# Weight set-up of a 64-sequence tower: from a block ahead of the step list into the list itself

**Profile.** The page is one execution under the profiler, slowest core; times in us unless marked ns, Lnnn a source line. Parts: engine busy times, 40 slices in busy tenths (PEclk is TensorE's granted clock), DMA queues, the critical chain, the costliest instruction groups (busy, mean ns, idle before and its releaser), DMA issues.

```text
span 2236.8 us, 52352 instructions
## 1 busy us (share of the span) xinstructions
PE 2095.8 (94%) x18981; PEld 1818.4 (81%) x18981; DVE 1749.4 (78%) x4027; ACT 1434.8 (64%) x3251; POOL 1302.1 (58%) x1577
## 2 busy tenths in 40 slices
PE   3489999999999999999999999998897999999998
PEld 2378888888888888888888888887786888898887
DVE  3476678998889988899889898887787666665787
ACT  3377877677776777776777767766532555454565
POOL 0366556666566665666666666554313666664775
PEclk7699999999999999999999999999898999999999
DMA  6661023232232322323323323243255565744776
GB/s 181 187 176 29 16 72 82 81 119 86 87 85 81 113 92 86 86 81 101 104 77 90 86 79 121 70 121 132 100 167 174 177 205 170 231 121 119 219 218 183
DMA packets 240318, 268.92 MB, mean 120 GB/s; under 512 B 127296, under 2 KB 168192, under 8 KB 240064
## 3 DMA queue, kind: packets, MB, share of 16 engines
q1 hardware_dynamic: 203184, 183.06, 27.1%
q0 software_dynamic: 32400, 81.06, 12.6%
q10 hardware_dynamic: 4480, 1.46, 0.4%
HBM read 137.55 MB, written 138.15 MB: 123 GB/s over the span
## 4 chain that ended last, share of the span: by engine, by line
PE 35%; DVE 10%; DMA 7%; issue 6%; POOL 3%; ACT 2%; SPq 0%; DVEq 0%; POOLq 0%; ACTq 0%
PE bank L1225 12%; PE bank L907 7%; DMA xs_by_expert<-arena,SIDX 4%; PE bank L957 4%; PE bank L1313 3%; PE bank L1382 2%; DMA arena<-xs_by_expert,ridx 2%; PE bank L1359 2%; POOL xs_by_expert L1700 2%; DVE arena L1795 1%; PE bank L1292 1%; PE bank L916 1%; DMA arena<-x_pairs 1%; DVE arena L1746 1%; PE bank L1430 1%
## 5 line engine op out<-in xcount | busy, mean ns | idle before, releaser
L1527 ACT ACTIVATE arena<-bank,bupc 128x256 f32<-128x256 f32 (+1 forms) x1024 | 403.9, 523 | 27.9 <-PE bank L1225 27.6
L1225 PE MATMUL bank<-arena,Wup 128*128 128x256 f16 x3072 | 375.6, 274 | 10.7 <-DVE arena L1832 5.6
L1313 PE MATMUL bank<-Wdn,arena 128*128 128x256 f16 x3072 | 366.8, 273 | 3.0 <-DVE arena L1795 2.9
L1225 PEld LDWEIGHTS bank<-arena,Wup 128*128 128x128 f16 x3072 | 297.3, 98 | 59.5 <-issue 12.5
L1313 PEld LDWEIGHTS bank<-Wdn,arena 128*128 128x128 f16 x3072 | 297.6, 98 | 38.9 <-DVE arena L1795 4.2
L907 PE MATMUL bank<-arena 128*128 128x256 f16 x2760 | 321.9, 274 | 5.3 <-DMA arena<-x_pairs 4.3
L907 PEld LDWEIGHTS bank<-arena 128*128 128x128 f16 x2760 | 269.7, 98 | 39.5 <-DMA arena<-x_pairs 6.6
L1652 POOL TENSOR_TENSOR arena<-arena,gb 128x512 f32<-128x512 f32 x128 | 167.8, 1318 | 194.2 <-ACT arena L1470 193.4
L1795 DVE TENSOR_TENSOR arena<-arena 128x512 f16<-128x512 f32 x256 | 248.5, 976 | 19.6 <-ACT arena L1527 17.9
L1700 POOL DMA_INDIRECT xs_by_expert<-arena,SIDX x128 | 126.9, 991 | 166.4 <-issue 131.3
L1662 POOL DMA_INDIRECT arena<-in_L_tok_emb,idx x64 | 66.9, 1045 | 205.0 <-DVE arena L1759 142.1
(11 more groups left out here) (226 smaller groups left out, 4695.8 us busy)
## 6 DMA issues: line engine op xcount, KB each, us to landing
xs_by_expert<-zero SPq DMA_DIRECT2D x32, 2048.0 KB, 9.4
y_by_slot<-arena SPq DMA_DIRECT2D x71, 256.0 KB, 2.4
h_rows<-arena SPq DMA_DIRECT2D x32, 256.0 KB, 2.5
x_pairs<-arena SPq DMA_DIRECT2D x32, 256.0 KB, 2.0
arena<-x_pairs SPq DMA_DIRECT2D x32, 256.0 KB, 4.6
arena<-h_rows SPq DMA_DIRECT2D x32, 256.0 KB, 5.0
out<-arena SPq DMA_DIRECT2D x32, 256.0 KB, 2.8
expert_weights<-arena SPq DMA_DIRECT2D x10, 768.0 KB, 4.6
```

The source lines that it names most:

```text
L1225: i = pe.matmul(dst, lhs, rhs, start=(n == 0), stop=(n == len(pairs) - 1))
L1313: i = pe.matmul(ps(g, n)[:, j * D:(j + 1) * D], xa[:, k, j * P:(j + 1) * P], wa[:, k], start=q + j + k + p == 0, stop=q == 3 and j == G - ...
L1527: i = act.activation(dst[:, m], ps(g, n)[:, m * GT:(m + 1) * GT], ACT.Relu, scale=IWS, bias=bupc[:, l, 2 * q + m:2 * q + m + 1])
```

**Old kernel.**

| | before |
|---|---|
| time, median of 3 runs (lowest to highest) | 2238.52 us (2236.17 to 2246.99) |
| the profiled execution's own time / span | 2238.86 / 2236.8 us |
| TensorE matmul (PE) busy | 2095.8 us, 94% of the span |
| VectorE (DVE) busy | 1749.4 us, 78% |
| ScalarE (ACT) busy | 1434.8 us, 64% |
| GpSimd (POOL) busy | 1302.1 us, 58% |
| mean granted TensorE clock | 0.975 of full speed |
| moved by DMA | 268.92 MB, mean 120 GB/s |

**Task.**

```python
h = emb[x] + pos[:Tx][None, :, :]
for l in range(2):
    residual = h
    q, k, v = h @ wq[l], h @ wk[l], h @ wv[l]
    attn = softmax(where(causal, q @ k.T * inv_sqrt_d, -inf))
    h = _layer_norm(residual + (attn @ v) @ wo[l], ga[l], ba[l])
    m = relu(h @ wup[l] + bup[l]) @ wdown[l] + bdown[l]
    h = _layer_norm(h + m, gm[l], bm[l])
h = h + gated_slot_attention(_layernorm(h), norm_weight, w_q, w_k, w_v, w_f, gnorm_weight, w_o)
scores = softmax(layernorm(h) @ router_w)             # 8 experts, the best two of each token
y[e] = (silu(xf @ gate_w[e]) * (xf @ up_w[e])) @ down_w[e]
h = h + shared_expert(xf) + sum_of_the_two(scores, y)
```

**Modification.** The block and its meeting of engines are gone. Turns (`wt`, `at`), products (`mm`) and halves (`wu`, `wd`) become steps of the list, run once, each before its first user. SyncE loads x and the weights of layer 0; ScalarE loads those of layer 1 and of the attention once layer 0's halves are made. Raw weights lie in memory of tiles that the list uses later. Expert weights go through one load buffer and one buffer of halves, a third of an expert at a time, paced along the first stage; the first `gp` and `B` steps no longer wait for them. Clearing of the expert rows starts after the first turn of layer 1. The diff, cut to its core:

```diff
 def stage_rows():
+
     rows = []
     for k in range(3):
-        before = (f"st{k - 1}/D", 1) if k else ("st2/D", 2)
-        rows += [(f"sl{k}/S", .5, [], [before]), (f"arrive{k}/L", 3.0, [f"sl{k}/S"], []),
-                 (f"st{k}/A", .55, [f"arrive{k}/L"], [("keepw/S", 2)]), (f"st{k}/D", .62, [f"st{k}/A"], [])]
-    return rows + [("keepw/S", .5, ["st2/D"], [])]
+        ready = ([f"st{k - 1}/D"], []) if k else ([], [("st2/D", 1)])
+        kept = ([f"kw{k - 1}/S"], []) if k else ([], [("kw2/S", 1)])
+        rows += [(f"sl{k}/S", .5, *ready), (f"arrive{k}/M", 30.0, [f"sl{k}/S"], []),
+                 (f"st{k}/A", .55, [f"arrive{k}/M"] + kept[0], kept[1]), (f"st{k}/D", .62, [f"st{k}/A"], []),
+                 (f"kw{k}/S", .5, [f"st{k}/D"], [])]
+    return rows
+
+
+def weight_rows():
+
+    rows = [("lx/L", 5.0, []), ("ids/D", 1.5, ["lx/L"]), ("ids/P", .3, ["ids/D"]), ("idx/D", .3, ["ids/P"]),
+            ("lc/L", 9.0, ["lq.0/L"]), ("nws/D", 1.2, ["lc/L"])]
+    for l in range(2):
+        prev = ("lx/L", "wd.0/A")[l]
+        rows += [(f"lq.{l}/L", 6.0, [prev]), (f"lu.{l}/L", 5.0, [f"lq.{l}/L"]), (f"ld.{l}/L", 5.0, [f"lu.{l}/L"])]
+        rows += [(f"wt{w}.{l}/P", .55, [f"lq.{l}/L"]) for w in range(3)]
+        rows += [(f"wt{w}.{l}/A", .62, [f"wt{w}.{l}/P"]) for w in range(3)]
+        rows += [(f"mm0.{l}/P", 1.8, [f"wt0.{l}/A", f"wt1.{l}/A"]), (f"mm1.{l}/P", 1.8, [f"wt2.{l}/A"])]
+        for w in range(2):
+            rows += [(f"mm{w}.{l}/A", .62, [f"mm{w}.{l}/P"]), (f"mm{w}.{l}/D", .72, [f"mm{w}.{l}/A"])]
+        for n in "ud":
+            rows += [(f"w{n}.{l}/A", 1.95, [f"l{n}.{l}/L"]), (f"w{n}.{l}/D", 2.3, [f"w{n}.{l}/A"])]
+    rows.append(("la/L", 6.0, ["ld.1/L"]))
+    for n in range(5):
+        rows += [(f"at{n}/P", .55, ["la/L"]), (f"at{n}/A", .9, [f"at{n}/P", "nws/D"]), (f"at{n}/D", .9, [f"at{n}/A"])]
+    return [(*r, []) for r in rows]
...
-ONCE = {"gp/A": ("keepw/S",), "B0/D": ("keepw/S",), "B1/D": ("keepw/S",), "ews/S": ("o1.0/A",), "tab0/D": ("rank/D",)}
...
+ONCE = {"ews/S": ("o1.0/A", "kw2/S"), "tab0/D": ("rank/D",), "gather.0/G": ("idx/D",), "o1.1/A": tuple(f"at{n}/P" for n in range(5)),
+        "q/P": ("at0/D",), "k/P": ("at1/D",), "fv0/P": ("at2/D", "at3/D"), "w/P": ("at4/D",)}
+for l in range(2):
+    ONCE |= {f"t.{l}/P": (f"mm0.{l}/D",), f"v.{l}/P": (f"mm1.{l}/D",), f"up0.{l}/P": (f"wu.{l}/D",), f"dn0.{l}/P": (f"wd.{l}/D",)}
...
-        if at[:2] in ("sl", "st") and at[2] in "012" or at[:3] in ("arr", "kee") and at[4] in "wve":
-            return 12.0 * g - 120.0
+        if at[:2] in ("sl", "st", "kw") and at[2] in "012" or at[-1] == "M":
+            return PACE * 2.0 * g
...
-        slots_cut = taken_slots[0]
-        taken_slots[0] = late
-        NSTAGE, NEW = 4, 2
-        STAGE = [cut() for _ in range(NSTAGE)]
-        EW = [cut(3).bitcast(F16).rearrange("p (w a k d) -> p w a k d", w=3, a=2, k=KB) for _ in range(NEW)]
-        assert taken_slots[0] <= slots_cut <= NSLOT
+        STAGE = cut()
+        EW = cut().bitcast(F16).rearrange("p (a k d) -> p a k d", a=2, k=KB)
+        assert taken_slots[0] <= NSLOT
+
+
+        def raw(n):
+
+            return cut(n).rearrange("p (w k d) -> p w k d", w=n, k=KB)
+
+        QKVO, RUP, RDN, WT = ([None] * NL for _ in range(4))
+        for l in range(NL):
+            taken_slots[0] = (first_layer, second_layer)[l]
+            QKVO[l] = raw(4)
+            RUP[l], RDN[l] = cut(4), cut(4)
+            WT[l] = raw(3)
+            assert taken_slots[0] <= (second_layer, late)[l]
+        ATT = raw(5)
+        assert taken_slots[0] <= late
+        ids = arena[0:SEQS, late * SLOT:late * SLOT + 3 * P].rearrange("p (a t) -> p a t", a=3)
+        xi, xf, xneg = ids[:, 0].bitcast(I32), ids[:, 1], ids[:, 2]
...
-        def wait_staged(eng):
-            eng.wait_ge(s_slo, NSET + 3 * NX)
-            for n in range(NEW):
-                eng.wait_ge(wt_stored[n], 16 * len(range(n, NX, NEW)))
...
-        with nc.Block() as block:
-            @block.sync
-            def _(sp):
-                sp.dma_start(xi, x).then_inc(s_load[L_X], 16)
-                for l in range(NL):
-                    for n, w in enumerate((wq, wk, wv, wo)):
-                        sp.dma_start(QKVO[l][:, n], w[l].rearrange("(k p) d -> p k d", p=P)).then_inc(s_load[L_QKVO + l], 16)
-                for n, w in enumerate((a_q, a_k, a_f, a_v, a_o)):
-                    sp.dma_start(ATT[:, n], w.rearrange("(k p) d -> p k d", p=P)).then_inc(s_load[L_ATT], 16)
-                for l in range(NL):
-                    sp.dma_start(RUP[l].rearrange("p (k f) -> p k f", k=KB),
-                                 wup[l].rearrange("(k p) f -> p k f", p=P)).then_inc(s_load[L_UP + l], 16)
-                    sp.dma_start(RDN[l].rearrange("p (k d) -> p k d", k=FB),
-                                 wdown[l].rearrange("(k p) d -> p k d", p=P)).then_inc(s_load[L_DN + l], 16)
-                for n in range(NSTAGE):
...
-                for n in range(3 * NL):
-                    act.wait_ge(s_sfull, 2 + n)
-                    act.activation(flat(WT[:, n // 3, n % 3]), bank[1 + n][:], ACT.Copy).then_inc(s_rawt, 1)
...
-                pool.wait_ge(s_load[L_ROWS], 16 * (1 + 5 * NL))
...
-                for n in range(3 * NL):
-                    if n % 3 == 0:
-                        pe.wait_ge(s_load[L_QKVO + n // 3], 64)
-                    turn(QKVO[n // 3][:, n % 3], 1 + n)
-                pe.wait_ge(s_load[L_ATT], 80)
-                for n in range(5):
-                    if n == 1:
-                        pe.wait_ge(dve_step, 6)
-                        pe.wait_ge(s_rawt, 3 * NL)
-                    turn(ATT[:, n], (7 + n) % 8)
-                for n in range(2 * NL):
...
-        ROWS = layer_rows(0) + layer_rows(1) + slot_rows() + early_rows() + stage_rows()
+        ROWS = layer_rows(0) + layer_rows(1) + slot_rows() + early_rows() + stage_rows() + weight_rows()
...
+            pool.wait_ge(wt_stored, 16 * 3 * NX)
...
+                def load_third(n):
+                    e, kind = divmod(n, 3)
+                    w, ws = ((gate_w, sg_w), (up_w, su_w), (down_w, sd_w))[kind]
+                    c = slice((e - NE) * D, (e - NE + 1) * D)
+                    src = w[e] if e < NE else ws[:, c] if kind < 2 else ws[c, :]
+                    if n:
+                        sp.wait_ge(stage_low, n)
+                    sp.dma_start(STAGE.rearrange("p (k d) -> p k d", k=KB),
+                                 src.rearrange("(k p) d -> p k d", p=P)).then_inc(stage_full, 16)
+
+                def keep_third(n):
+                    e, kind = divmod(n, 3)
+                    sp.wait_ge(stage_low, n + 1)
+                    sp.dma_start(wtab[e * P:(e + 1) * P, kind * 2 * KB * D:(kind + 1) * 2 * KB * D],
+                                 EW.rearrange("p a k d -> p (a k d)")).then_inc(wt_stored, 16)
+
+                sp.dma_start(xi, x).then_inc(s_load[L_X], 16)
+                for n, w in enumerate((wq, wk, wv, wo)):
+                    sp.dma_start(QKVO[0][:, n], w[0].rearrange("(k p) d -> p k d", p=P)).then_inc(s_load[L_QKVO], 16)
+                sp.dma_start(RUP[0].rearrange("p (k f) -> p k f", k=KB),
+                             wup[0].rearrange("(k p) f -> p k f", p=P)).then_inc(s_load[L_UP], 16)
+                sp.dma_start(RDN[0].rearrange("p (k d) -> p k d", k=FB),
+                             wdown[0].rearrange("(k p) d -> p k d", p=P)).then_inc(s_load[L_DN], 16)
                 kept = [0]
                 for at, g in ORDER:
                     if at in ("x.0/S", "x.1/S"):
                         turn_h(g, int(at[2]))
+                        if at == "x.1/S" and g == 0:
+                            sp.wait_ge(s_const, NCONST)
+                            clear(0)
                     elif at in ("sl0/S", "sl1/S", "sl2/S"):
-                        n = 3 * g + int(at[2])
-                        if n >= NSTAGE:
-                            sp.wait_ge(s_slo, NSET + n - NSTAGE + 1)
-                            load_expert(sp, n)
-                    elif at == "keepw/S":
-                        keep_weights(g)
+                        load_third(3 * g + int(at[2]))
+                    elif at in ("kw0/S", "kw1/S", "kw2/S"):
+                        keep_third(3 * g + int(at[2]))
...
+                        sp.wait_ge(wt_stored, 16 * 3 * NX)
...
+                        if g == 0:
+                            pe.wait_ge(*taken(0, f"mm0.{l}"))
...
+                                i = pe.transpose(ps(0, n)[:, kk * D + k * P:kk * D + (k + 1) * P],
+                                                 src[:, k, kk * P:(kk + 1) * P], ident[:])
+                        done(0, n, i)
+                    elif stem == "mm":
+                        for w in ((0, 1), (2,))[q]:
+                            pe.wait_ge(*taken(0, f"wt{w}.{l}"))
+                        vacant(0, n)
+                        for k in range(KB):
```

(206 more changed lines are left out.)

177 lines of the change are left out of this document (34 added, 143 removed).

**Effect.** The edit saved 1.4% of the run time.

The changed kernel takes 2210.87 us (median of 4 runs, 2207.9 to 2214.32) against 2242.22 us for the kernel before beside it: ratio 0.9862, 95% interval 0.9829 to 0.9895, so 31 us less. Its profiled execution has a span of 2206.2 us, 30.6 less than the profile of before.

What follows compares the result with a forecast made beforehand. TensorE was taken to bound the first stage, leaving only idle time at the start to save. 41 us sooner, less 4 for the filling, plus 2 given back, made 39 us: 2199 us, 8 in 10 between 2181 and 2222.

Steps and rivals of the forecast that it cites:

- TensorE bounds the first stage, so only its idle time at the start can be saved: First stage: TensorE busy 1230.12 of 1240 us from 210 to 1450 us; 71.9 us idle up to 120 us.
- First gather near 10 us, first matmul of layer 0 near 32 us, 41 us sooner: Start: gather no longer waits for the engines' meeting; 17 us to the matmul plus about 5 us for shared DMA engines.
- Weight work that falls into the filling costs 4 us: Pipeline filling, 73.5 to 120 us: some 11 us of weight work meets 16.1 us of idle time, costing 4 us.
- Freed waits and thinner staging give 2 us: First slot-attention steps and expert-weight staging: the freed wait and thinner staging give perhaps 2 us back.
- Later stages only shift: Behind the first stage: later stages only move in time, with no gain or loss of their own in the sum.
- The other side, SyncE held for 2 us by each of 30 thirds: Expert-weight staging: holding SyncE ahead of needed turns loses 60 us against 39 won, about 2260 us; slower given 0.05.

**Why the prediction was right, and which term was off.**

The main cause of the 31 us is that the list of steps, and with it the first group, starts while weights still load, instead of behind a block at whose end all engines meet. With that block kept and only the new staging of expert weights put in, the kernel took 2241.95 us against 2240.23 us: nothing of the gain is there without the early start.

- **TensorE bounds the first stage, so only its idle time at the start can be saved: right.** From 210 to 1450 us it idles 10.6 us after and 9.9 us before. Up to 210 us its idle time fell from 77.6 to 55.2 us.
- **First gather near 10 us, first matmul of layer 0 near 32 us, 41 us sooner: nearly right.** They came at 6.1 and 34.5 us, the matmul 39.0 us sooner. The way between was worse than thought, 28.4 us instead of 22. Most of the excess over the 17.1 us of before is a wait for rows of constants: VectorE's addition of the position rows came 18.7 us behind the gather, not 10.4, as it waits until all eleven loads of rows have landed, at 24.8 us; the position rows alone had landed 2.2 us after their issue. That is some 8 us where 5 were reckoned. Another 2.9 us lie behind the addition. ScalarE was issuing loads until 26.5 us, four small loads of columns and one of the router among them, and only then made the first group's halves and the copies that the products wait for; TensorE waited 12.6 us for these copies. With these five loads issued by GpSimd the addition still came at 24.3 us, the first matmul at 31.0 us, and the kernel took 2201.92 us, which is not clear of the scatter between runs. The Trainium skill, "DMA: Bandwidth & Descriptors", section "Issuing engines are not separate DMA queues", says that issuing from several engines saves only the sequencer's time to start a transfer, "which is usually small relative to the DMA itself". Here it was not small: two 4 KB loads of columns held ScalarE's queue for 7.67 us and landed about 9.8 us after their issue, and the same two, issued earlier, took GpSimd 1.80 us.
- **Weight work that falls into the filling costs 4 us: wrong, and this is the mis-sized term.** It was reckoned that TensorE's idle time while the pipeline fills would take up most of some 11 us of turns and products. The lead of 39 us shrank to 21.3 us at the eighth group (24.6 in a second profile of the same kernel), a cost of 15 to 18 us. TensorE's idle time from its first matmul of layer 0 to 120 us did not shrink but rose from 16.1 to 26.7 us. Two parts of the cost show. The first is at the second group: by its first matmul the lead had fallen from 39.0 to 29.9 us. ScalarE issued 11 loads, of layer 1 and the attention, from 43.3 us on and took up the second group's copy only at 54.6 us, and TensorE waited 10.6 us for that group's turn. From the addition of that group's position rows to its first matmul it took 14.9 us. With these loads issued by SyncE ahead of the list it took 8.4 us; but SyncE then issued until 33.5 us, the first group's first matmul slipped to 40.8 us, and the kernel took 2206.6 us, no resolved difference. The second part is the late turns and products themselves. When they were made twice, 7.9 us more work, the eighth group came 6.9 us later and the end 15.2 us later. Most of them lie between the first matmuls of the second and third groups, where TensorE worked 24.04 of 24.95 us: there the work is paid in full, and idle time elsewhere in the filling is no use to it. How the part at the second group splits between issuing and transfer was not separated, and why the end moved by more than the eighth group is open.
- **Freed waits and thinner staging give 2 us: not there.** The kernel before with that part alone had a ratio of 1.0013 (0.9999 to 1.0026). What the later clearing of the expert rows gives was not measured by itself; it was issued at 55.6 us before and at 103.6 us after.
- **Later stages only shift: open.** The lead grew by another 3.0 and 7.4 us behind the last gather in two profiles of the changed kernel, and shrank by about 2 us in the kernel with the staging alone. These few microseconds vary between executions; whether part of them belongs to the change was not settled. They make up for part of the undersized cost in the sum, and that is luck: at the eighth group only about half of the forecast 39 us was there.
- **The other side, SyncE held for 2 us by each of 30 thirds: did not happen.** Between the eighth group and the last the lead went from 21.3 to 23.2 us; it did not decay while the thirds were staged. At the median the load of a third held SyncE for 0.43 us and its store for 0.32 us.

The sum was 41 - 4 + 2 = 39 us. In the first pair of profiles it ran 39.0 - 17.7 + 0 = 21.3 us at the eighth group, + 1.9 to the last gather, + 7.4 behind it, 30.6 us. The direction and the range held; the size was off by about a fifth of what was forecast.

**What to carry to other kernels.**

When a set-up block is dissolved into a pipelined list, look where in the filling its work will lie: idle time of the bounding engine absorbs only what lies in it, and the rest counts at full price. Read the lead over the old kernel at milestones (first gather, first matmul, later groups), since what is left once the pipeline is full is most of what reached the end here (21.3 of 30.6 us). Look at which queue issues the first loads: an engine that issues makes no copies, and the first group waits for it. Look also at what the first step really waits for: here one wait for all rows of constants held an addition that needs one of them.

**What was not expected of the hardware.**

The small column loads held ScalarE's queue for long while other loads were under way: 1.21 and 2.30 us for two of 1 KB, 7.67 us for two of 4 KB and 3.43 us for one of 8 KB, against 0.73 us for that last one and 1.80 us for the pair of 4 KB from GpSimd. GpSimd issued them earlier, from 5.4 to 7.9 us, and SyncE's queue was held 8.70 us by one plain load of 256 KB at 6.9 us; so it is not shown that the shape of the columns is the cause. In the filling of the changed kernel the granted TensorE clock fell to 0.50, the lower level of 1.2 GHz, in the stretch from 50 to 62 us, where TensorE had been busy 1.36 of 12 us:

```profile
50.00:62.00 12.00, 1.36 (x7) 0.94 (x6) 2.04 (x3) 3.09 (x6) 6.78 (x8) 0.50 1.13 305
```

From 49.0 to 51.3 us the clock was 0.50 too, and eight turns of weights took 1.97 us there; from 79 to 84 us it was 1.00, and sixteen such turns took 1.91 us.
